# An expert's ten token tiles in groups of 2, 4 and 4 instead of 4, 4 and 2

### What does this kernel compute?

```python
# n = 4096 tokens, D = 256, H = 1024, E = 8, k = 2, cap = 1280
exp_batches = jnp.einsum('nec,nd->ecd', sec_mask, xt)          # gather of each expert's rows
h = jnp.einsum('ecd,edh->ech', exp_batches, c_fc) + fc_bias    # first layer
h = jax.nn.gelu(h, approximate=False)
exp_out = jnp.einsum('ech,ehd->ecd', h, c_proj) + proj_bias    # second layer
out = jnp.einsum('nec,ecd->nd', cb_weight, exp_out)            # weighted scatter-add
```

### What was edited?

`GROUPS` becomes (2, 4, 4) tiles, and with it `first` becomes 2. In proj(1), which still has four tiles, only the first two of the next expert's tiles are transposed and copied; the eight others follow the eight units of its fc(0). The gathers' two semaphores then count two and eight tiles instead of four and six.

```diff
-    GROUPS = [(0, 4), (4, 4), (8, CT - 8)]
+    GROUPS = [(0, 2), (2, 4), (6, CT - 6)]
...
                                 ins.then_inc(y_mm, 1)
-                                if g == 1 and e + 1 < E:
+                                if g == 1 and e + 1 < E and t - t0 < first:
                                     T(e + 1, 1 - p, t - t0, i + 1 + p)
...
                                 if g == 1 and e + 1 < E:
-                                    T(e + 1, t - t0)
+                                    if t - t0 < first:
+                                        T(e + 1, t - t0)
                                     split_low(e + 1, 1 - p, t - t0)
```

### What did one profiled run look like?

One profiled execution on the slowest core, in us unless ns is written; L12 is line 12 of the kernel. 1 busy time (PEld: TensorE's weight loads), 2 busy tenths in 40 slices (PEclk: granted clock), 3 DMA queues, 4 the chain that ended last, 5 costly groups with the idle time before them and its releaser, 6 DMA issues. The chain is left out here.

```text
span 1585.8 us, 47870 instructions
## 1 busy us (share of the span) xinstructions
PE 1274.3 (80%) x18732; PEld 953.5 (60%) x18732; DVE 1117.3 (70%) x4302; ACT 587.7 (37%) x1428; POOL 307.7 (19%) x268
## 2 busy tenths in 40 slices
PE   6899700069788888888898999882499999999997
PEld 3344300034577777777777777771276687678666
DVE  7665499957477777777777777778566756665672
ACT  0357796444222222222222222222144444444442
POOL 0000000028000000000000000003735544553423
PEclk9899955579755555555555555555699999999998
DMA  5000000043200000000000000002324535453412
GB/s 193 1 0 0 0 0 0 0 129 117 66 7 10 10 10 10 10 10 10 10 10 10 10 10 10 10 10 87 111 32 111 109 69 72 108 108 41 106 21 34
DMA packets 50817, 66.36 MB, mean 42 GB/s; under 512 B 9056, under 2 KB 40960, under 8 KB 50496
## 3 DMA queue, kind: packets, MB, share of 16 engines
q0 software_dynamic: 16176, 23.70, 9.4%
q1 hardware_dynamic: 32608, 37.31, 7.3%
q10 hardware_dynamic: 1840, 2.36, 0.5%
HBM read 42.90 MB, written 20.45 MB: 40 GB/s over the span
## 5 line engine op out<-in xcount | busy, mean ns | idle before, releaser
L869 PE MATMUL gru_ps_g<-ffn_R 128*128 128x128 f16 x1584 | 356.3, 274 | 4.0 <-PEq L623 4.0
L1345 PE MATMUL ex_ps_f<-ex_xg,all_ewh_fc 128*128 128x512 f16 (+1 forms) x768 | 205.5, 345 | 0.5 <-DVE ex_xg L1418 0.5
L1360 PE MATMUL ex_ps_y<-all_ewh_pj,ex_Gh 128*128 128x256 f16 x640 | 174.5, 273 | 0.0
L1360 PE MATMUL ex_ps_y<-all_ewh_pj,ex_Gl 128*128 128x256 f16 x640 | 174.4, 273 | 0.0
L1360 PE MATMUL ex_ps_y<-all_ewl_pj,ex_Gh 128*128 128x256 f16 x640 | 174.4, 273 | 0.0
L966 ACT ACTIVATE gru_r<-gru_ps_g 128x32 f32<-128x32 f32 x256 | 50.6, 198 | 318.2 <-PE gru_ps_g L886 318.2
L1301 POOL DMA_INDIRECT out_dram<-ex_y,all_sidx x80 | 124.7, 1559 | 216.4 <-ACT ex_y L1402 204.0
L1389 ACT ACTIVATE ex_gel<-ex_ps_f,all_fcb 128x512 f32<-128x512 f32 (+1 forms) x192 | 118.1, 616 | 108.7 <-PE ex_ps_f L1345 108.7
L734 PE MATMUL dn_ps_d<-dn_qh,ffn_wTh 128*128 128x512 f16 x96 | 38.2, 397 | 145.7 <-DVE dn_ql L762 145.7
L869 PEld LDWEIGHTS gru_ps_g<-ffn_R 128*128 128x128 f16 x1584 | 146.5, 105 | 4.2 <-POOLq L845 4.2
L880 PE MATMUL gru_ps_g<-gru_gainh,ffn_R 128*128 128x16 f16 x2048 | 97.7, 177 | 56.8 <-issue 56.8
(11 more groups left out here) (222 smaller groups left out, 3230.8 us busy)
## 6 DMA issues: line engine op xcount, KB each, us to landing
all_wst_fc<-in_c_fc_dram SPq DMA_DIRECT2D x8, 1024.0 KB, 6.2
all_wst_pj<-in_c_proj_dram SPq DMA_DIRECT2D x8, 1024.0 KB, 10.6
state_rows<-gru_rows SPq DMA_DIRECT2D x33, 128.0 KB, 1.8
lg_xin<-in_xT_dram SPq DMA_DIRECT2D x8, 512.0 KB, 7.0
dn_xin<-in_xT_dram SPq DMA_DIRECT2D x8, 512.0 KB, 4.7
out_dram<-dn_rows SPq DMA_DIRECT2D x8, 512.0 KB, 3.2
out_dram<-all_cst SPq DMA_DIRECT2D x20, 64.0 KB, 1.7
ex_got<-state_rows,all_gidx POOLq DMA_INDIRECT x80, 4.0
```

What stands on the lines that cost most here:

```text
L869: ins = pe.matmul(o, w, x, start=(m == 0 and j == 0), stop=True, skip_group_check=True)
L1345: ins = pe.matmul(ps_f[u % RFC][:, 0:nt * P], w, x, start=(n == 0), stop=(n == 3 * K - 1))
L1360: ins = pe.matmul(ps_y[t % 2][:, 0:D], x[gb][:, k, cs], w[p][1][:, k], start=(n == 0), stop=(n == 3 * HM - 1))
```

### How long did it take before?

| what | before |
|---|---|
| median of 3 runs | 1589.81 us (1589.62 to 1590.07) |
| the profiled execution, its own time | 1587.56 us |
| its span in the profile | 1585.8 us |
| TensorE busy | 1274.3 us, 80% of the span |
| VectorE busy | 1117.3 us, 70% |
| ScalarE busy | 587.7 us, 37% |
| GpSimd busy | 307.7 us, 19% |
| chain that ended last | TensorE 27% (second layer 13%, first layer 13%, transposes 1%), GpSimd 1% |

### What did the forecast say?

The prediction took TensorE to set the expert stage's pace, with VectorE setting it in each expert's narrowed first group. Adding 6.3 us for seven experts and 2.6 us for the first, about 9 us, gave 1598.8 us, range 1593.5 to 1603.

### Did it help?

The edit cost 0.54% of the run time.

The changed kernel took 1595.78 us (median of 6 runs, 1594.78 to 1599.87) beside 1589.71 us for the kernel before in the same round of runs (1584.64 to 1590.95): a ratio of 1.0054, with a 95% interval of 1.0036 to 1.0072. (The ratio is worked out over the runs and is not the quotient of the two medians, which is 1.0038.) Measured again in another round of runs, it took 1597.34 us beside 1585.16 us, 1.0073 (1.0057 to 1.0090). The profiled execution took 1599.87 us, its span 1597.7 us.

The account below looks back on a forecast made before the run.

Parts of the forecast that it names:

- TensorE does the same work, so there is little to gain: Expert stage: every matmul, transpose, gather and store is kept, so steady TensorE work per expert is unchanged.
- the way to no slowdown: Buffers between engines absorb VectorE's lag, leaving 1.1 us at the start: about 1590.5 us; chance 0.13 within 0.2%.
- VectorE's round takes 1.0 us against TensorE's 0.87 us: An expert's first group: 256-column unit's split 0.66 us plus tile's copy 0.33 us, against TensorE's unit plus transposes 0.65 + 0.22.
- 0.9 us lost per expert, 6.3 us in seven: First group of seven experts: VectorE makes it 8 x 0.13 = 1.0 us longer, 0.9 us counted as lost in each.
- The first expert loses 1.1 us of work and 1.5 us to the clock and VectorE's lag, 2.6 us: At the wait for ten gathers: 0.44 + 0.65 us less work done, plus an estimated 1.5 us afterwards.
- The sum: Whole kernel: 6.3 us in seven experts plus 2.6 us in the first, about 9 us slower.

### Why was the prediction right, and where its sizes were off?

The kernel became slower because VectorE, and not TensorE, sets the pace in the first group of each expert once that group is 256 columns wide and carries a tile's transposes after every unit. That made the period from expert to expert 55.45 us instead of 54.40 us. With the groups left at 2, 4 and 4 and only two of the eight tiles transposed in that group, two ahead of it in the predecessor's second layer and four under 512-column units, the period was 54.39 us again, and 7.2 of the 10.9 us that the expert stage had lost were saved. With the tiles left there and VectorE's low split taken out of that group, it was 54.55 us. A second cost, 3.3 us, sits in the first expert alone, where TensorE waited 4.10 us for all ten gathers and then worked on at half clock; with the gathers counted in three batches 5.4 us were saved, more than this cost, since the narrow first group can then start early. The forecast was 1598.8 us, 9 us above the kernel before; measured were 6 us in the first set of runs (1595.78 against 1589.71, interval 5.7 to 11.4 us) and 12 us in another (1597.34 against 1585.16), with 10.9 us inside the expert stage by the trace.

**TensorE does the same work, so there is little to gain.** Right for the work: the instructions are equal in number and the period returns to 54.39 us when the transposes are spread. What was named only in passing, in the way to no slowdown, is a gain hidden in the first expert. Its first group needs two gathered tiles instead of four; with the gathers counted in three batches instead of two the first expert was done 2.5 us earlier than in the kernel before (65.5 against 68.1 us), 0.4 us of it because two transposes moved on to the next expert. With these put back as well it was 1.6 us earlier (66.5 us). The change as made could not use this, because the third tile waited for all ten gathers.

**VectorE's round takes 1.0 us against TensorE's 0.87 us.** Right to 0.01 us: 0.99 and 0.88 us in the trace. TensorE's unit halves with the columns (1.30 to 0.65 us), VectorE's pair of splits does not: 1.06 us on 512 columns (from 1307.01 to 1308.07 before) and 0.66 us on 256. The tile's copy, 0.33 us, does not shrink at all. So 1.39 us under TensorE's 1.52 us becomes 0.99 us over 0.88 us. The row of the kernel before at which that pair starts:

```profile
1307.01 0.42 DVE L1438 TENSOR_SCALAR ex_Gh<-ex_gel 128x512 f16<-128x512 f32 x1
```

The Trainium skill says in "VectorE: DVE Perf Modes", section "The TRN2 errata — SBUF-src ops pay a fixed extra latency per instruction", that one large tile pays a fixed cost once and many small ones pay it each time; this trace agrees, with 0.13 us more per pair than half of 1.06 us.

**0.9 us lost per expert, 6.3 us in seven.** The mechanism was right and the term too small: the period grew by 1.05 us, 7.4 us in seven. (The seven steps together grew by 7.7 us; 0.4 us of that is transposes that the first expert no longer does for its successor.) The first group took 8.08 us (1309.67 to 1317.75), where TensorE alone needs 8 x 0.88 = 7.0 us. The prediction took the difference of the rates over eight units, 8 x 0.13 = 1.0 us, and counted 0.9 of it. That this is so near 1.05 us is partly luck, since the rates differ over five steps only. The trace has two parts: the third transpose comes 1.25 us after the second instead of 0.88, as the first gelu, split and copy take that long to get through, and the five others come at VectorE's pace, 0.99 to 1.06 us apart. That is 0.37 us of latency, and 5.07 - 4.40 = 0.67 us of rate. With VectorE's low split left out, 0.90 of the 1.05 us were gone, though ScalarE's work was the same; the 0.15 us left are latency at the third transpose.

**The first expert loses 1.1 us of work and 1.5 us to the clock and VectorE's lag, 2.6 us.** The pause and the lower clock were right; the 1.5 us for clock and lag, given without a working, was too small: from the landing of the gathers the first expert took 3.3 us longer. The wait for the last gathers grew from 0.59 to 4.10 us, and TensorE then worked 4.7 us at 1.2 GHz, where the kernel before was at 2.4 GHz from the landing on. That alone is about 2.3 us by an estimate, half of the 4.7 us. With 1.1 us less work done and 0.3 us of VectorE's lag it makes 3.7 us, less the 0.44 us of two transposes that moved on to the next expert: 3.3 us. The Trainium skill describes in "TensorE: Matmul & The Clock Gate", section "HAM oscillation — how this bites in real kernels", how work that follows a wait for a transfer starts cold. This trace agrees that the work after the 4.10 us wait got 0.50; it shows no fall at that wait, since 0.50 was granted ahead of it too. The run that let TensorE go on after six gathers agrees as well, with 0.91 from 1136 to 1140 us and 5.4 us saved.

**The way to no slowdown, that the buffers absorb VectorE's lag.** It did not hold. The transposes' two PSUM buffers couple each transpose to the copy two tiles earlier; 45 weight loads of transposes waited for a copy, where one did before.

**The sum.** 9 us were forecast and the stage lost 10.9 us, of which the two costs hold 10.7: both terms were short, by 1.1 and 0.7 us. (The rest is the 0.4 us that moved into the last expert, less 0.15 us at the ends of the stage.) Both edits together, the spread transposes and the finer count of gathers, took the whole loss away, 458.0 us for the stage against 459.35 us before.

### What carries over to other kernels?

When a tile gets narrower, list every engine that works once per tile and ask which of its costs do not shrink: the engine that was just under the limit with wide tiles can be over it with narrow ones, although its total work is unchanged. Work with a fixed cost of its own (here a tile's transposes and copy) belongs under the wide units. And a count of transfers that was split to suit one grouping has to be split anew with the grouping, or an early start only moves the wait, here to a place where it also kept the clock at 0.50 for 4.7 us of work.

### What did the runs show of the hardware?

A TensorE wait for VectorE hardly shows in the matmul rows: seven waits, 1.4 us in total, where seven periods lost 7.4 us. The weight loads show 45 waits with 12.3 us, which is too much; only the start-to-start distance and the period give the size.

The stages ahead of the experts, untouched by any of the edits, ended up to 5 us apart from one execution to the next (first gather issued between 1122.42 and 1127.45 us), nearly half of the effect under study. The stage itself repeated to 0.3 us in two executions of the changed kernel.
